# A vision tower with two expert stages: half 0's norm and pick moved among attention's last pairs, up products three ahead

**Profile.** One profiled execution on the slowest core, in us unless ns is written; L12 is line 12 of the kernel. 1 busy time (PEld: TensorE's weight loads), 2 busy tenths in 40 slices (PEclk: granted clock), 3 DMA queues, 4 the chain that ended last, 5 costly groups with the idle time before them and its releaser, 6 DMA issues.

```text
span 313.0 us, 6613 instructions
## 1 busy us (share of the span) xinstructions
PE 286.2 (91%) x2345; PEld 231.5 (74%) x2345; DVE 200.6 (64%) x464; ACT 160.4 (51%) x314; POOL 123.8 (40%) x125
## 2 busy tenths in 40 slices
PE   7998999999899999979887999899989999999990
PEld 5878876674444455756566988889989999999880
DVE  0654876453777223989985797669495877634336
ACT  2645747764574354343524685556844775444400
POOL 7186376421696002000000069967796053223220
PEclk9999999999999999999999999999997999999997
DMA  7999300008999993800003000084228623211145
GB/s 245 426 410 454 124 3 3 2 2 265 325 164 175 184 137 98 331 2 0 0 6 140 2 0 2 0 337 157 78 68 296 214 68 99 73 50 37 50 126 136
DMA packets 24032, 41.39 MB, mean 132 GB/s; under 512 B 8033, under 2 KB 17865, under 8 KB 23489
## 3 DMA queue, kind: packets, MB, share of 16 engines
q1 hardware_dynamic: 15328, 34.11, 35.5%
q10 hardware_dynamic: 7024, 3.37, 5.5%
q0 software_dynamic: 1648, 3.50, 3.4%
HBM read 30.78 MB, written 10.19 MB: 131 GB/s over the span
## 4 chain that ended last, share of the span: by engine, by line
PE 70%; DVE 13%; ACT 8%; issue 4%; DMA 4%; SPq 1%; DVEq 0%; POOL 0%; ACTq 0%; POOLq 0%
PE ps L1704 10%; PE ps L1706 10%; PE ps L1705 10%; PE ps L1947 4%; PE ps L1684 4%; PE ps L1916 4%; PE ps L1690 3%; PE ps L1698 3%; PE ps L1789 3%; PE ps L1803 3%; PE ps L1767 2%; PE ps L1680 2%; PE ps L2313 2%; DMA X<-patches 2%; DVE acc L1669 2%
## 5 line engine op out<-in xcount | busy, mean ns | idle before, releaser
L655 POOL TENSOR_TENSOR wslot<-wraw,wslot 128x352 fp32r<-128x352 f32 (+1 forms) x34 | 34.3, 1009 | 2.5
L697 POOL DMA_INDIRECT yd<-yrow,xrow x16 | 17.8, 1113 | 42.1 <-ACT yrow L1054 42.1
L671 POOL CAST rows<-cst 96x6 uint32<-96x6 f32 x2 | 0.3, 193 | 58.7 <-DVE xlo L1107 58.7
L913 ACT ACTIVATE wslot<-wraw 128x1408 fp32r<-128x1408 f32 (+1 forms) x19 | 21.2, 1121 | 1.9 <-issue 1.9
L1704 PE MATMUL ps<-wslot,xT_hi 128*128 x64 | 21.9, 342 | 0.0
L1706 PE MATMUL ps<-wslot,xT_hi 128*128 x64 | 20.6, 323 | 0.0
L1705 PE MATMUL ps<-wslot,xT_lo 128*128 x64 | 20.6, 322 | 0.0
L1636 DVE TENSOR_TENSOR hp<-sil_t,ps 128x352 f32<-128x352 f32 x16 | 8.3, 520 | 12.3 <-PE ps L1706 8.6
L1916 PE MATMUL ps<-w1a,xn 128*64 x32 | 15.8, 606 | 0.4 <-issue 0.3
L1916 PE MATMUL ps<-w1s,xn 128*64 128x512 f32 x32 | 15.6, 605 | 0.3 <-DVE w1s L1256 0.3
L1947 PE MATMUL ps<-w2a,hgT 128*64 x64 | 15.5, 385 | 0.0
(11 more groups left out here) (295 smaller groups left out, 946.5 us busy)
## 6 DMA issues: line engine op xcount, KB each, us to landing
xd<-pad SPq DMA_DIRECT2D x1, 6144.0 KB, 44.6
wraw<-moe_gu SPq DMA_DIRECT2D x7, 704.0 KB, 5.9
w1a<-w1x SPq DMA_DIRECT2D x1, 4096.0 KB, 16.4
w2a<-w2x SPq DMA_DIRECT2D x1, 4096.0 KB, 25.1
wraw<-moe_down SPq DMA_DIRECT2D x6, 384.0 KB, 5.6
wraw<-moe_gu ACTq DMA_DIRECT2D x3, 704.0 KB, 5.2
xrow<-xd SPq DMA_DIRECT2D x16, 128.5 KB, 2.1
fw<-ffn_w SPq DMA_DIRECT2D x2, 1024.0 KB, 10.6
```

The costliest lines, as they stand in the source:

```text
L655: pool.tensor_tensor(lo[:, piece], raw[:, piece], hi[:, piece].bitcast(F32), ALU.subtract)\
L697: pool.indirect_dma_start(yd, bass.IndirectOffsetOnAxis(xrow[t % ROW_SLOTS][:, EMB:EMB + 1].bitcast(U32), 0), yrow[:, t % 2, :], None).the ...
L913: act.activation(hi, raw, ACT.Copy).then_inc(S["w_hi"], 1)
```

**Old kernel.**

| what | value |
|---|---|
| time, median of 3 runs | 316.58 us (313.83 to 317.44) |
| profiled execution: time, span | 314.79 us, 313.0 us |
| PE, DVE, ACT, POOL busy | 91%, 64%, 51%, 40% of the span |
| chain of work that ended last | PE 70%, DVE 13%, ACT 8%, issue 4%, DMA 4% |
| products of zeros (L1680), whole kernel | 44 records, 12.6 us busy |

**Computes.**

```python
h = h + attn(layernorm(h), W_kqv)                # 16 heads, causal, alibi
x = layernorm(h)
last = x[:, -1, :]                               # one row an image
logits = gelu(last @ Wp1 + bp1) @ Wp2 + bp2      # 8 experts
sel = argmax(softmax(logits))                    # the image's expert
r = gelu(x @ W1[sel] + b1[sel]) @ W2[sel] + b2[sel]    # 256 -> 512 -> 256
h = h + x + 0.3 * (r @ Wo + bo)
```

**Patch.**

- Half 0's norm: its square moves from ACT to DVE, its root and scale one step earlier in the pair loop, and the predictor's first product ahead of pair 6's values. ACT's gelu table load and gelu come before the last turned copies. Pair 7's values come after the predictor's second product, and its scaling after the first weight copy.
- Products of zeros after pair 6's values: from 12 (3, 2, 3 and 4, the first three of them ahead of pair 7's values) to 7 (4 and 3). The mean of half 1 goes behind the first up products.
- Up products go three banks in turn (0, 1, 4) and run further ahead: turns trail by two pairs, downs by three, result turns by four. The turned rows have one bank instead of two.
- Half 1's softmax uses a tanh, exp(x) = (1 + tanh(x/2)) / (1 - tanh(x/2)), in the gelu's table, so two table loads inside the stage go; DVE has five more small operations.
- GpSimd's splits of the next stages' weights wait for half 1's pick. The store of `pad_id` is issued at pair 3; the residual operations move one pair later.

```diff
+UP_BANK = (0, 1, 4)
+TURN_BANK = 2
+ROWS_BANK = 5
+RESULT_BANK = 3
...
+            pool.wait_ge(S["pick_ready"], 2)
             pool.wait_ge(S["linear_in"], 48)
             pool.tensor_copy(kv_hi[:, :, :], qkv[:, :, EMB:]).then_inc(S["kv_hi"], 1)
...
             for p in range(PAIRS + 2):
+                if p == PAIRS + 1:
+                    act.preload_act_table_set("gelu_and_others")
+                    predictor_gelu(0)
+                    act.preload_act_table_set("natural_log_exp_and_others")
                 if p >= 2:
                     turned_probs(p - 2)
...
                 if p == PAIRS:
-                    square(1, 0)
-                if p == PAIRS + 1:
                     inverse_root(1, 0)
...
             for p in range(PAIRS + 3):
-                if p >= 3:
...
+                if p >= 4:
+                    result_rows(p - 4)
                 if p < PAIRS:
...
+                    hidden_gelu(p)
+                if p == 0:
                     predictor_gelu(1)
                 if 1 <= p <= PAIRS:
                     second_matrix(p - 1)
-
-                if p == 2:
-                    act.preload_act_table_set("natural_log_exp_and_others")
-                    predictor_exp(1)
-                    act.preload_act_table_set("gelu_and_others")
+                if p == 1:
+                    predictor_tanh(1)
...
-            for p in range(PAIRS + 3):
+            for p in range(PAIRS + 2):
                 if p < PAIRS:
                     scores_max(p)
...
                 if p == PAIRS - 1:
                     centre(1, 0, h)
...
+                    dve.wait_ge(norm_dve[0], NORM_DVE["centre", 1])
+                    dve.tensor_tensor(sq[:, :, half(0)], xc[:, :, half(0)], xc[:, :, half(0)], ALU.mult)\
+                       .then_inc(norm_act[0], 1)
+                if p == PAIRS:
+                    scale(1, 0, xn)
+                if p == PAIRS + 1:
+                    predictor_logits(0)
+                if 3 <= p < PAIRS + 2:
+                    scale_values(p - 3)
...
             first_matrix(0)
             one_hot(0)
+            scale_values(PAIRS - 1)
+            first_matrix(1)
             centre(1, 1, h)
...
+            first_matrix(2)
+            scale(1, 1, xn)
...
-            for p in range(2, PAIRS + 3):
+            for p in range(2, PAIRS + 2):
                 if p < PAIRS:
                     scores(p)
-                if p <= PAIRS + 1:
-                    turn_probs(p - 2)
-                if p >= 3:
-                    values(p - 3)
-                if p == PAIRS + 2:
-                    predictor_up(0)
+                turn_probs(p - 2)
...
                 if p == PAIRS + 1:
-                    keep_busy(0, 3)
-
-            keep_busy(5, 2)
+                    predictor_up(0)
+                if p >= 3:
+                    values(p - 3)
+
             predictor_down(0)
-            keep_busy(5, 3)
-            pe.wait_ge(S["attn_added"], PAIRS)
-            mean(1, 1, h)
-            keep_busy(5, 4)
+            keep_busy(0, 4)
+            values(PAIRS - 1)
+            keep_busy(0, 3)
...
-            for p in range(PAIRS + 3):
+            for p in range(PAIRS + 4):
                 if p < PAIRS:
                     load_expert(p)
                     rows_up(p)
-                if 1 <= p <= PAIRS:
-                    turn_rows(p - 1)
+                if p == 0:
+                    pe.wait_ge(S["attn_added"], PAIRS)
+                    mean(1, 1, h)
+                if p == 1:
+                    variance(1, 1)
+                if p == 2:
+                    predictor_up(1)
+                if 2 <= p <= PAIRS + 1:
+                    turn_rows(p - 2)
                 if p == 2:
                     predictor_down(1)
-                if 2 <= p <= PAIRS + 1:
-                    rows_down(p - 2)
-                if p >= 3:
-                    turn_out(p - 3)
...
+                if 3 <= p <= PAIRS + 2:
+                    rows_down(p - 3)
+                if p == PAIRS + 2:
                     variance(2, 0)
+                if p >= 4:
+                    turn_out(p - 4)
```

More of the change, by code:

```diff
@@ L798, in invert_sums, with predictor_gelu @@
                 act.activation(rsums[:, p % 2, :, :], rsums[:, p % 2, :, :], ACT.Exp, scale=-1.0).then_inc(S["inverted"], 1)
+            def predictor_gelu(t):
+                act.wait_ge(S["p1_mm"], t + 1)
+                act.activation(act8[:, t, :], ps[:, NORM_BANK[1][t], 0:8], ACT.Gelu, bias=col("bp1"))\
+                   .then_inc(S["p1_act"], 1)
             for p in range(PAIRS + 2):
+                if p == PAIRS + 1:
+                    act.preload_act_table_set("gelu_and_others")
+                    predictor_gelu(0)
+                    act.preload_act_table_set("natural_log_exp_and_others")
                 if p >= 2:
@@ L817, in _, with predictor_tanh @@
                                    ACT.Exp).then_inc(S["prob_ready"], 1)
[L819 to L822, removed]
+            def predictor_tanh(t):
+                act.wait_ge(S["p2_logit"], t + 1)
+                act.activation(ex8[:, t, :], lg[:, t, :], ACT.Tanh, bias=nmx[:, t:t + 1], scale=0.5)\
+                   .then_inc(S["p2_exp"], 1)
             def predictor_exp(t):
@@ L832, in one_hot_columns @@
                                .to_broadcast([PARTS * EXP, 8, SLOT]), ACT.Copy).then_inc(S["hot_columns"], 1)
-            act.preload_act_table_set("gelu_and_others")
-            predictor_gelu(0)
-            act.preload_act_table_set("natural_log_exp_and_others")
             predictor_exp(0)
@@ L843, in _ @@
             act.activation(w1s[:, 0, 1, :], w1a[:, bass.ds(e, 1), 1, :], ACT.Copy).then_inc(S["w1_second"], 1)
+            one_hot_columns(0)
             square(1, 1)
-            one_hot_columns(0)
             inverse_root(1, 1)
@@ L860, in _, with hidden_gelu, result_rows @@
             act.wait_ge(S["w2a_in"], 32)
[L862 to L865, removed]
-            for p in range(PAIRS + 3):
-                if p >= 3:
[L868 to L872, removed]
-                if p < PAIRS:
[L874 to L879, removed]
+            def hidden_gelu(p):
+                act.wait_ge(S["f1_mm"], p + 1)
+                if p >= 2:
+                    act.wait_ge(S["f1_t"], p - 1)
+                act.activation(hg[:, p % 2, :], ps[:, UP_BANK[p % 3], :], ACT.Gelu).then_inc(S["f1_gelu"], 1)
+            def result_rows(p):
+                act.wait_ge(S["f2_mm"], p + 1)
+                if p >= 2:
+                    act.wait_ge(S["f2_t"], p - 1)
+                act.activation(rr[:, p % 2, :], ps[:, ROWS_BANK, 0:EMB], ACT.Copy).then_inc(S["f2_ready"], 1)
+            for p in range(PAIRS + 3):
+                if p >= 4:
+                    result_rows(p - 4)
+                if p < PAIRS:
+                    hidden_gelu(p)
+                if p == 0:
                     predictor_gelu(1)
@@ L882, in _ @@
                     second_matrix(p - 1)
-                if p == 2:
-                    act.preload_act_table_set("natural_log_exp_and_others")
-                    predictor_exp(1)
-                    act.preload_act_table_set("gelu_and_others")
+                if p == 1:
+                    predictor_tanh(1)
                 if p == 3:
                     one_hot_columns(1)
+                    act.wait_ge(S["pad_ready"], 1)
+                    with nc.allow_non_contiguous_dma(reason="one number a row"):
+                        act.dma_start(xd.rearrange("(b p) f -> p b f", p=TILE)[:, :, EMB], pad_id[:, :].bitcast(F32))\
+                           .then_inc(S["prefilled"], 16)
                 if p == PAIRS - 1:
                     act.preload_act_table_set("natural_log_exp_and_others")
-                if p == PAIRS + 1:
-                    square(2, 0)
+            square(2, 0)
+            result_rows(PAIRS - 1)
             inverse_root_twice(0)
@@ L1186, in scale_values, with predictor_logits, predictor_pick @@
                    .then_inc(S["attn_scaled"], 1)
+            def predictor_logits(t):
+                dve.wait_ge(S["p2_mm"], t + 1)
+                link(dve.tensor_tensor(lg[:, t, :], ps[0:8, NORM_BANK[1][t], 32:40], col("bp2", 0, EXP)[0:8], ALU.add))
+                link(dve.max(mx8[:, t, :], lg[:, t, :]))
+                dve.tensor_scalar(nmx[:, t:t + 1], mx8[:, t, 0:1], -0.5 if t else -1.0, None, ALU.mult)\
+                   .then_inc(S["p2_logit"], 1)
+            def predictor_pick(t):
+                dve.wait_ge(S["p2_exp"], t + 1)
+                if t == 1:
+                    dve.tensor_scalar(lg[:, t, :], ex8[:, t, :], -1.0, 1.0, ALU.mult, ALU.add)
+                    link(dve.tensor_scalar(pr8[:, t, :], ex8[:, t, :], 1.0, None, ALU.add))
+                    link(dve.reciprocal(lg[:, t, :], lg[:, t, :]))
+                    link(dve.tensor_tensor(ex8[:, t, :], pr8[:, t, :], lg[:, t, :], ALU.mult))
```

(98 more changed lines are left out.)

**Effect.** Slower: a run takes 0.81% more time than it did.

The kernel after takes 318.54 us (median of 20 runs, 315.18 to 323.73), the one before 314.83 us (20 runs, 313.83 to 318.09). The ratio is 1.0081, with a 95% interval of 1.0053 to 1.0108: slower by 0.8%.

A forecast was written before the change was run, and what follows sets the result against it. PE, holding 70% of the chain, was taken to carry the gain to the end: 2.3 + 2.1 - 1.1 = 3.3 us, giving 313.3 us, range 310.8 to 316.6; chances 0.48 faster, 0.43 within 1%, 0.09 slower.

The forecast's parts named there:

- The seam gains 2.3 us: Between attention's last values and the first up products: pick ends at 68.0 us, up products start at 70.2, 2.3 gained.
- Stalls of the first pairs give back 2.1 us: Behind the first up products: splits after half 1's pick and up products further ahead of gelus save 2.1 us.
- The mean inside the stage takes back 1.1 us: Half 1's mean now stands inside the stage instead of among zero products, which costs 1.1 us.
- Later pairs keep PE full: In the stage's later pairs: PE stays full and one turn bank instead of two leaves enough time; no loss counted.
- The strongest other way: Delayed splits collide with VectorE's residuals; the single turn bank stalls pairs some 5 us, kernel 318.5 us; slower given 0.09.

**Why the prediction was wrong.**

The forecast was 313.3 us, faster by 1%. The measured time was 318.54 us, the ratio 1.0081, slower. (The forecast took its 3.3 us from 316.58 us, the median of three runs; twenty runs gave 314.83 us, so that the same gain would have meant 311.5 us.) **The main cause:** the expert stage became 5.96 us longer (57.22 instead of 51.26 us from its first up product to half 1's output product), which more than eats the 3.63 us by which it starts earlier. About half of the new time is one knot around half 1's pick, where PE idled, ran at half clock and waited; most of the rest is the stage's last part. With three edits against these (two products of zeros where PE idled, half 1's pick earlier in VectorE's order, result rows ahead of weight copies in ScalarE's) the stage took 54.01 us, and the ratio was 1.0000 (0.9973 to 1.0026).

- *The seam gains 2.3 us,* 2.24 us from the pick to the first up products as before. The earlier pick came as forecast, the 2.24 us did not: the up products start 3.63 us earlier. The pick ended at 67.60 us (forecast 68.0), and only 1.27 us passed from it to the first up products, not the 2.24 us of before. In the kernel before, PE's last zero products ran until 72.5 us and held them; they are fewer now and end at 68.9 us.
- *Stalls of the first pairs give back 2.1 us.* Right as far as it went: the kernel before's stalls (2.89 us by the starts) are gone, and PE was busy 9.50 of the first 9.50 us. But the step counted only what goes. GpSimd's split of the next stages' weights now starts with half 1's pick and meets VectorE's one-hot behind it (0.92 us, half 0's 0.23 us), so that the fifth pair's weight copy, short in itself, comes late: 1.23 us of PE's time.
- *The mean inside the stage takes back 1.1 us.* Measured 1.17 us.
- *Later pairs keep PE full.* This is the step that failed. The two pairs around the pick cost 0.82 us idle, 1.59 us of half clock, 1.05 us of waiting and the 1.23 us just told, 4.7 us in all. With two products of zeros in the idle place the clock stayed at full speed and the stage took 1.40 us less; with the pick ahead of the turned rows in VectorE's order it took 1.69 us less.
- *One step more of depth costs nothing at the end.* The forecast said nothing of the drain. From the turn of the seventh pair's gelu on, the stage took 15.52 us instead of 13.08 us for the same work, 2.44 us more: the last pairs have no up products any more under which a late result row could hide. With result rows ahead of the weight copies the stage took 1.02 us less; the rest, 1.4 us, was not tried.
- *The strongest other way: delayed splits collide with the residuals and stall the pairs through the single turn bank by 5 us.* Its time of 318.5 us was near what came, its mechanism was not: from the sixth to the eighth up products a pair took 5.25 us in both kernels, residuals or not. And with the splits started as early as their weights land, as before the change, the kernel took 323.00 us (ratio 1.0229): in this kernel the delay helps.

Added up against the forecast: the seam and the stalls brought 2.1 us more than forecast, and the knot (4.7 us), the last part (2.4 us) and a slower start of the stage (0.5 us) took 7.7 us that it had at nothing. So +3.3 us of gain became a loss of 2.3 us.

What stays open: what held the fourth up products for 0.82 us, as the profile names no wait there and the products of zeros only fill it; what part of the last 1.4 us at the stage's end is the deeper pipeline itself; and how each part weighs in the time, apart from the stage, since the intervals of the single edits overlap that of the kernel after. With all three edits the stage's result is out 1.05 us earlier than in the kernel before. In the profiled executions 0.6 us of it reach the end (span 312.4 against 313.0 us); that is less than the ratio's interval can show. The kernel with the two products of zeros alone showed one more fall of the clock, at 152 to 156 us, in its one profiled execution; the one with all three edits showed none there.

**What to carry to other kernels.**

When work is moved away from before a stage, look at what it was standing in front of: the result that the stage needs in its middle (here half 1's pick) must be early in every engine's own order, not only have its inputs early. A deeper pipeline is paid for in its last steps, where the long operations under which it hid are gone; count the drain as a term of its own. And where zero products go, check the thinnest stretch that is left: here the clock fell right behind it, and the products that followed paid for it (3.79 us instead of 2.20 us).

**What the runs showed of the hardware.**

- Two products of zeros (4 records, 1.1 us) in a place where PE idled 0.82 us kept the granted clock at 1.00, in both traces of kernels that had them; without them it fell to 0.50 for some 3 us, in both traces of the kernel after and in those of the two kernels with one other edit each. And the kernel before, by its windows of two us, was idle for 1.21 of the 4 us from 78 to 82 us and kept 1.00, while the kernel after was idle for 1.05 of them and fell. So idle time alone does not tell it.
- An 8x8 operation on VectorE, else 0.15 to 0.32 us, took 1.77 and 2.02 us beside GpSimd's splits, and ended when they ended (87.62 against 87.59 us, 91.03 against 91.01 us). A reciprocal beside the second split kept its 0.15 us. The Trainium skill's page "SBUF — State Buffer", section "Who interferes with whom", calls the port pair that the two engines share an exclusive lock, held for a whole instruction, which `tensor_scalar` can take and `tensor_reduce` can't. The trace agrees on the first; the one reduction there (0.15 us) started 0.03 us ahead of the split, so that it doesn't test the second.
